# Attention in two layers of a four-layer network: k spread over 128 rows in one, another order on TensorE in the other

## What was changed

In layer 3 each head's k is kept alone in its own plane `k_one[g][:, h, :]` of 128 partitions, zero but for the head's 32. Four DMAs per group, issued by SyncE, spread `k_st` into it, and four zero fills on GpSimd come first. The score and maximum products of layer 3 contract over all 128 rows, with the whole `q_st` or `q_less` as the other operand. Its slot order on TensorE changes too: the first maximum pair comes ahead of the scores, `values` follows the second score, and the stacks come behind the fourth. `probs` of layer 3 holds only the columns in use. In layer 2 `LAG` goes from 1 to 2, the stack, transposes and projections come behind the second score, and `values` is cut in two column halves of 256, ahead of the third score and behind the fourth.

```diff
-    LAG = 2 if causal else 1
+    LAG = 2
@@ layer 3: operands
-        k_st = [sb(f"k_st{g}", [P, N], F32R) for g in range(G)]
+        k_st = [sb(f"k_st{g}", [P, N], F32R) for g in range(2 if causal else G)]
+        k_one = [sb(f"k_one{g}", [P, H4, N], F32R) for g in range(G)] if causal else None
-        probs = [sb(f"probs{i}", [P, H4, N]) for i in range(T)]
+        probs = [sb(f"probs{i}", [P, H4, N - P * i if causal else N]) for i in range(T)]
@@ def maximum, TensorE
+                if causal and n == 0:
+                    ub = 0 if kind == "ahead" else b + int(name[1] + 2 >= G)
+                    pe.wait_ge(k_in[ug], 16 * H4 * (ub + 1))
...
+                    if causal:
+                        last = pe.matmul(bank[:, i, 0:keys(qt)], q_st[ug][:, qt * P:(qt + 1) * P],
+                                         k_one[ug][:, h, 0:keys(qt)], start=True, stop=True)
@@ def scores, TensorE
+                if causal:
+                    last = pe.matmul(bank[:, rows(kt)], k_one[g][:, h, kt * P:(kt + 1) * P],
+                                     q_less[g % 2][:, rows(kt)], start=True, stop=True)
@@ body, TensorE
+                        if causal:
+                            if kt == 3:
+                                whole()
+                            if unit[0]:
+                                maximum(kind, b, *unit[0], "S", g, kt, 0)
+                            scores(kind, b, g, kt, 0)
+                            scores(kind, b, g, kt, 1)
+                            if value:
+                                values(*value, rows(value[4]), True, True)
+                            scores(kind, b, g, kt, 2)
+                            if causal and kt == 2:
+                                scores(kind, b, g, kt, 3)
+                            if unit[1]:
+                                maximum(kind, b, *unit[1], "S", g, kt, 1)
+                            if not (causal and kt == 2):
+                                scores(kind, b, g, kt, 3)
...
                         scores(kind, b, g, kt, 0)
                         if unit[0]:
                             maximum(kind, b, *unit[0], "S", g, kt, 0)
+                        scores(kind, b, g, kt, 1)
                         if kt == 0 and stacks:
                             stack(kind, b, "QS", g, *stacks)
                         if kt == 1 and stacks:
                             stack(kind, b, "KS", g, *stacks)
-                        if kt == 3:
-                            whole()
-                        scores(kind, b, g, kt, 1)
                         if kt == 2:
                             turn_maxima_and_out(...)
+                        whole()
+                        if value:
+                            values(*value, slice(0, N // 2), True, False)
                         scores(kind, b, g, kt, 2)
-                        if value:
-                            values(*value, 0)
                         if unit[1]:
                             maximum(kind, b, *unit[1], "S", g, kt, 1)
                         scores(kind, b, g, kt, 3)
                         if value:
-                            values(*value, 1)
-                        if kt < 2:
-                            whole()
+                            values(*value, slice(N // 2, N), False, True)
@@ GpSimd, ahead of the loop
+                    for g in range(G):
+                        pool.memset(k_one[g][:, :, :].bitcast(F32), 0.0).then_inc(k_zero, 1)
@@ SyncE
+                    score.done(sp, kind, b, "KS", job_g)
+                    for h in range(H4):
+                        sp.dma_start(k_one[ug][32 * h:32 * h + 32, h, :].bitcast(F32),
+                                     k_st[ug % 2][32 * h:32 * h + 32, :].bitcast(F32)).then_inc(k_in[ug], 16)
```

More of the change, by code:

```diff
@@ L1026, in act_jobs @@
                 job = [JOB_AT[g, kt]] if more and (g, kt) in JOB_AT else []
[L1027 to L1031, removed]
-                if kt == 3:
-                    names += job
-                names += [("E", g, kt, 1), ("E", g, kt, 2), ("E", g, kt, 3)]
-                if kt < 2:
-                    names += job
+                stack = [("QS", g)] if kt == 0 and stacks else [("KS", g)] if kt == 1 and stacks else []
+                exps = [("E", g, kt, h) for h in range(H4)]
+                if causal:
+                    names += (job if kt == 3 else []) + exps + stack + (job if kt < 2 else [])
+                else:
+                    names += exps[:2] + stack + job + exps[2:]
         return names
@@ L1043, in dve_jobs @@
                 unit = more or later(g, 1 if kt < 2 else 2)[0] == 0
[L1044 to L1049, removed]
+                turned = [("MO", g)] if kt == 2 else []
+                names += [("S", g, kt, 0)] if unit else []
+                names += [] if causal else turned
+                names += [("S", g, kt, 1)] if unit else []
+                names += turned if causal else []
         return names
@@ L1092, in attention @@
             mask_zero, mask_ready, silu_ready, gated, heads_done, sq_ready, ln_var, log_ready, rstd_ready, dve_ln, \
-                heads_ln, w_centred, past_only, pair_seen, probs_seen = (sem(n) for n in (
+                heads_ln, w_centred, past_only, pair_seen, probs_seen, k_zero = (sem(n) for n in (
                     "mask_zero", "mask_ready", "silu_ready", "gated", "heads_done", "sq_ready", "ln_var", "log_ready",
                     "rstd_ready", "dve_ln", "heads_ln", "w_centred", "past_only", "pair_seen",
-                    "probs_seen"))
+                    "probs_seen", "k_zero"))
+            k_in = [sem(f"k_in{g}") for g in range(G)]
         else:
@@ L1115, in rows, with weights @@
             return slice(kt * P if causal else 0, N)
[L1117 to L1121, removed]
+        def weights(kt, columns):
+            first = kt * P if causal else 0
+            return slice(columns.start - first, columns.stop - first)
         def keys(qt):
@@ L1260, in scores, with values @@
                 bank = open_score(kind, b, "E", g, kt, h)
[L1261 to L1266, removed]
+                if causal:
+                    last = pe.matmul(bank[:, rows(kt)], k_one[g][:, h, kt * P:(kt + 1) * P],
+                                     q_less[g % 2][:, rows(kt)], start=True, stop=True)
+                else:
+                    last = pe.matmul(bank[:, rows(kt)], k_st[g][32 * h:32 * h + 32, kt * P:(kt + 1) * P],
+                                     q_less[g % 2][32 * h:32 * h + 32, rows(kt)], start=True, stop=True)
+                last.then_inc(score.full, 1)
+            def values(kind, b, par, g, kt, columns, first, last_piece):
+                if first:
                     if kt == 0:
@@ L1271, in values @@
                     score.done(pe, kind, b, "E", g, kt, 3)
[L1272 to L1279, removed]
+                for h in range(H4):
+                    last = pe.matmul(pv[32 * h:32 * h + 32, columns], vaug[par][:, kt, H4 * g + h, :],
+                                     probs[kt][:, h, weights(kt, columns)], start=(kt == 0 and first),
+                                     stop=(kt == T - 1 and last_piece), skip_group_check=True)
+                if last_piece:
+                    last.then_inc(pv_round, 1)
             def ahead():
@@ L1336, in body @@
                         value = valued(kind, b, par, g, kt)
+                        if causal:
+                            if kt == 3:
[13 more added lines that the diff above has]
+                                scores(kind, b, g, kt, 3)
+                            if kt == 0 and stacks:
+                                stack(kind, b, "QS", g, *stacks)
+                            if kt == 1 and stacks:
+                                stack(kind, b, "KS", g, *stacks)
+                            if kt == 2:
+                                turn_maxima_and_out(kind, b, g, later(g, 1)[1] if group_behind(kind, g) else None,
+                                                    b * G + (g - 1) if group_before(kind, g) else None)
+                            if kt < 2:
+                                whole()
+                            continue
                         scores(kind, b, g, kt, 0)
@@ L1356, in body @@
                         if value:
-                            values(*value, 1)
-                        if kt < 2:
-                            whole()
+                            values(*value, slice(N // 2, N), False, True)
             def end():
                 for kt in range(T - LAG, T):
-                    values("last", NB - 1, 1, G - 1, kt, 0)
-                    values("last", NB - 1, 1, G - 1, kt, 1)
+                    values("last", NB - 1, 1, G - 1, kt, rows(kt), True, True)
                 turn_maxima_and_out("end", 0, 0, None, NB * G - 1)
@@ L1389, in high, with copy_stack @@
                 act.activation(hi[which][:, :], bank[:, :], ACT.Copy).then_inc(score.free, 1)
```

(71 more changed lines are left out.)

7 lines of the change are left out of this document (4 added, 3 removed).

## The program it belongs to

```python
# index 2, "second layer" of the change's title
qkv = jnp.einsum('bnd,ed->bne', z, W_qkv).reshape(b, n, 16, 3, 8).transpose(3, 0, 2, 1, 4)
q, kk, v = (qkv[0], qkv[1], qkv[2])
A = jax.nn.softmax(jnp.einsum('bhnd,bhmd->bhnm', q, kk) * scale, axis=-1)
out = jnp.einsum('bhnm,bhmd->bhnd', A, v)
# index 3, "third layer" of the change's title
k, q, v = _ln(k, kln_w, kln_b), _ln(q, qln_w, qln_b), v     # layer norm of each head
dot = jnp.einsum('bqhs,bkhs->bhqk', q, k) * scalefactor
dot = jnp.where(jnp.triu(jnp.ones((t, t), dtype=bool), k=1), -jnp.inf, dot)
out = jnp.einsum('bhqk,bkhs->bqhs', jax.nn.softmax(dot, axis=-1), v).reshape(b, t, e) @ Wu.T
```

## The kernel as it stood

| | |
|---|---|
| time, median of 3 runs | 2660.24 us (2654.26 to 2663.45) |
| the profiled execution's own time | 2647.61 us |
| its span in the profile | 2645.8 us |
| PE busy | 2328.4 us, 88% |
| DVE busy | 1769.6 us, 67% |
| ACT busy | 1386.5 us, 52% |
| POOL busy | 433.5 us, 16% |
| attention of layer 2, its score products | from about 590 to 1060 us |
| attention of layer 3, its score products | from about 2060 to 2570 us |

### One profiled run, no edit

One profiled execution on the slowest core, in us unless ns is written; L12 is line 12 of the kernel. 1 busy time (PEld: TensorE's weight loads), 2 busy tenths in 40 slices (PEclk: granted clock), 3 DMA queues, 4 the chain that ended last, 5 costly groups with the idle time before them and its releaser, 6 DMA issues. The chain is left out here.

```text
span 2645.8 us, 45201 instructions
## 1 busy us (share of the span) xinstructions
PE 2328.4 (88%) x13784; PEld 1557.0 (59%) x13784; DVE 1769.6 (67%) x4779; ACT 1386.5 (52%) x2519; POOL 433.5 (16%) x466
## 2 busy tenths in 40 slices
PE   5888788868888888899999999999995788888878
PEld 3444355533333333699999989999994344444437
DVE  5777888877777776665665656565566566566646
ACT  2444322226767676465555556555553456555544
POOL 1111243320000000100110100100001233233231
PEclk8999899979999999899999999999997667677769
DMA  3000000000000000200100000000000000000001
GB/s 80 0 0 0 1 0 0 0 0 1 1 1 0 0 0 1 65 0 0 32 1 0 12 22 0 0 0 1 0 0 0 1 1 1 2 1 2 1 1 32
DMA packets 16331, 17.47 MB, mean 7 GB/s; under 512 B 1969, under 2 KB 10814, under 8 KB 16190
## 3 DMA queue, kind: packets, MB, share of 16 engines
q1 hardware_dynamic: 12138, 12.38, 1.6%
q10 hardware_dynamic: 4052, 3.39, 0.5%
HBM read 13.67 MB, written 2.10 MB: 6 GB/s over the span
## 5 line engine op out<-in xcount | busy, mean ns | idle before, releaser
L1444 ACT ACTIVATE a_probs<-a_bank 128x512 f32<-128x512 f32 (+3 forms) x1024 | 484.0, 521 | 301.7 <-PE a_bank L1261 296.6
L1813 PE MATMUL moe_bank<-moe_w,moe_hT 128*128 128x128 f32 x4096 | 475.5, 276 | 0.0
L1813 PEld LDWEIGHTS moe_bank<-moe_w,moe_hT 128*128 128x128 f32 x4096 | 467.3, 192 | 2.5
L1865 ACT ACTIVATE moe_hT<-moe_bank,moe_b 128x512 f32<-128x512 f32 x512 | 349.6, 689 | 219.1 <-PE moe_bank L1804 215.5
L1261 PE MATMUL a_bank<-a_q_less,a_k_st 32*128 32x512 f32 (+3 forms) x1024 | 372.0, 481 | 63.4 <-ACT a_probs L1444 47.1
L1616 DVE TENSOR_REDUCE a_maxima<-a_best_scores 128x2 f32<-128x1024 f32 x256 | 303.4, 1222 | 107.1 <-PE a_best_scores L1241 106.5
L1612 DVE CUSTOM_DVE_ANT_0 a_best_scores<-a_best_scores,a_after_q 128x512 f32<-128x512 f32 (+3 forms) x512 | 237.8, 521 | 168.5 <-PE a_best_scores L1241 166.4
L1261 PEld LDWEIGHTS a_bank<-a_q_less,a_k_st 32*128 32x128 f32 x1024 | 165.1, 207 | 201.6 <-ACT a_probs L1444 137.9
L1989 DVE SCALAR_TENSOR_TENSOR all_xm<-moe_bank,moe_cw,all_xm 128x128 f32 x512 | 144.0, 344 | 208.2 <-PE moe_bank L1813 208.2
L1274 PE MATMUL a_bank<-a_probs,a_vaug 128*32 128x512 f32 (+3 forms) x2048 | 271.2, 607 | 1.3 <-ACT a_probs L1444 0.7
L128 POOL TENSOR_TENSOR all_ln_rstd<-all_ln_var,all_minus_half 128x4 f32<-128x4 f32 x75 | 77.3, 1031 | 1075.9 <-DVE all_ln_var L117 1074.6
(11 more groups left out here) (301 smaller groups left out, 3656.9 us busy)
## 6 DMA issues: line engine op xcount, KB each, us to landing
moe_w<-L_ffn_w SPq DMA_DIRECT2D x4, 1024.0 KB, 5.2
out<-all_x SPq DMA_DIRECT2D x8, 256.0 KB, 2.3
load_raw<-L_ffn_We SPq DMA_DIRECT2D x1, 512.0 KB
all_w<-L_ffn_w ACTq DMA_DIRECT2D x2, 256.0 KB
all_w_hidden<-L_attn_W_hidden ACTq DMA_DIRECT2D x1, 256.0 KB
load_raw<-L_attn_qkv_w SPq DMA_DIRECT2D x1, 192.0 KB
load_raw<-L_attn_W_qkv SPq DMA_DIRECT2D x1, 192.0 KB
load_raw_int<-L_ffn_w_gate SPq DMA_DIRECT2D x1, 192.0 KB, 11.8
```

Source lines behind the costliest of these rows:

```text
L1444: act.activation(probs[kt][:, h, rows(kt)], bank[:, rows(kt)], ACT.Exp, scale=SCALE)\
L1813: last = pe.matmul(bank[:, t * P:(t + 1) * P], hT[e % 2][:, f, t * P:(t + 1) * P], w2[wpar][:, e, f, :], start=(f == 0), stop=(f == F - 1))
L1865: act.activation(hT[e % 2][:, f, :], bank[:, :], ACT.Gelu, bias=b1[par][:, e * F + f:e * F + f + 1]).then_inc(to_act.free, 1)
```

## Expected

The prediction took TensorE to bound both attentions, in layer 3 at a low clock. From 2660 us it took 45 for layer 3 and 15 for layer 2 and added 5 for the start: 2605 us, range 2550 to 2670.

## Timing with the edit

Run time went down by 3.6%.

The changed kernel takes 2563.7 us (median of 10 runs, 2560.61 to 2569.63) against 2660.99 us (10 runs, 2650.48 to 2672.82): a ratio of 0.9635, 95% interval 0.9614 to 0.9656, or 97 us less. The profiled spans, 2558.7 against 2645.8 us, differ by 87 us, since the profiled execution of before (2647.61 us) is shorter than all those timed.

A forecast was written before the change was run, and what follows sets the result against it.

The forecast's parts named there:

- TensorE bounds both attentions: Attentions of layers 1 and 3: TensorE is busy 58 to 59 of 66 us, more than VectorE or ScalarE.
- The low clock is a sign of few rows, and 128 rows bring it to about 0.95: Layer 3: the 0.72 clock shows an array mostly unused; products over 128 rows should raise it to about 0.95.
- Layer 3: 45 us, all from that clock: Layer 3: a group takes 14.2 us instead of 15.6, 1.4 us less, times 32 groups: 45 us saved.
- Serial products cost 2.4 us a group: Layer 3: 10,240 columns a group take 4.8 us in a row; half was hidden before, so 2.4 us more.
- The start costs 5 us: Start of layer 3: the zero fills and the first spread by DMA lengthen it by about 5 us.
- Layer 2: 15 us from halving the product with v: Layer 2: halving this block lets ScalarE wait less for scores; 15 us taken as the gain.
- a bound of 70 us: Layer 2: most that halving the product with v could gain, 0.5 us a slot; VectorE and the order keep most.

## Looking back

### Why the prediction was right, and where its reason was not

The forecast was 2605 us, 55 us less; measured were 97 us less, 2563.7 us. The direction held and the size fell short. The main cause of the outcome is the new order of the work on TensorE. In layer 3 it brings 58 us by itself, with each head's products left on its own 32 of TensorE's 128 rows (its strip): that kernel took 2570.63 us, nearly the 2563.7 of the full change. In layer 2, where nothing but order, lag and the halved product changed, the change is worth 27 us. What decides is how the product with v stands among the scores: on strips, with that product moved one score later in layer 3 and nothing else, the kernel took 2636.6 us; with it in one piece instead of two halves in layer 2 of the changed kernel, 2620.57 us. The 128 rows are a second cure for layer 3, worth 39 us alone and 2 to 7 us beside the order.

- **TensorE bounds both attentions.** Held. Moving one product on TensorE alone, with no column more or less, moved the kernel by 66 us, and a swap that puts the maximum products of two heads beside the scores of the same two, so that four products share two strips in layer 2, moved it by 101.
- **The low clock is a sign of few rows, and 128 rows bring it to about 0.95.** The value held: layer 3 was granted 0.73 before and 0.96 after, 0.93 with the rows alone, and 0.63 with all its products on the same 32 rows, though TensorE was then busy 547 of 566 us. As a reason it was incomplete. Layer 2 of the kernel before also has its score products on 32 rows, with 512 columns each, and had 0.98. In layer 3 the clock falls behind an idle gap of TensorE of about 3 us in each batch, with 128 rows as well; the rows shorten the time at the low level behind it, in the same slot order from 25 us on average (10 to 37) to 5 (2 to 10).
- **Layer 3: 45 us, all from that clock.** This is the step that failed. The time was 60 us, and the sum gave the new order of layer 3 nothing. Measured by one profile each, layer 3 went from 548 to 491 us by the order alone, at a clock of only 0.81; to 509 us by the 128 rows alone; to 488.5 us by both. The rows' 39 us are near the 45 forecast, but beside the order they are worth 2 us in the trace and 7 in the medians (2570.63 against 2563.7, with runs from 2565.78 and up to 2569.63). Taking the order away from layer 3 and keeping the rows costs 22 us (2585.74 us).
- **Serial products cost 2.4 us a group.** Near, as far as the paces tell. At the high clock a group of 16 Exps took 16/1.36 = 11.8 us on strips in the new order and 16/1.15 = 13.9 us over 128 rows, 2.1 us more. The slope over 128 rows was (436 - 287) ns over 384 columns, 0.39 ns a column, where 0.47 was taken, so the group's 10,240 columns in a row take about 4.0 us instead of 4.8. In the new order this cost eats most of what the higher clock gives.
- **The start costs 5 us.** Near. From the first copy of q and k to the first Exp of layer 3 it took 38.6 us and takes 42.4 us. The fills are not in it: they take 7.4 us on GpSimd (1984.63 to 1992.01 us), long before the first spread starts at 2009.6 us. The spread is: TensorE waits for it once, 3.13 us, up to the first maximum product at 2013.66 us, and in no other place:

```profile
2013.66 1.19 PE L1240 MATMUL a_best_scores<-a_k_one,a_q_st 128*128 128x256 f32 x4 [3.13 <-DMA a_k_one<-a_k_st]
```

- **Layer 2: 15 us from halving the product with v.** The mechanism held, the term was mis-sized. With layer 2 undone the kernel took 2590.99 us, 27 us more than changed. With the product in one piece in its new place it took 2620.57 us, 57 us more. So halving is worth more than the layer's whole gain, and the new place with a whole product would have lost against before: 30 us in the medians, 16 in the spans (521.0 against 504.9 us). The forecast took a fifth of a bound of 70 us because VectorE and the order were thought to hold most of it; they did not.

The time lies inside the forecast's range partly by luck: two cures for the same wait were in the change, the sum counted one, and its 45 us stand for a gain that the other makes almost whole.

What is shown of the order: the place of the product with v, by 66 us in layer 3 on strips. The place of the transposes is worth 1 us in the medians. That four heads on four strips run at once is worth about 20 us in layer 3 on strips and 87 us or more in layer 2, by swapping which heads stand beside each other. Why the product's place is worth so much more in layer 3 than the shared strips is argued, not shown: one score later there are three rounds of strips in a slot instead of two, both other engines get their tiles later, and the clock falls to 0.73 with it. Not tried were the product's new place alone in the order of before, the same place over 128 rows, what the two slots of lag in layer 2 are worth alone, and whether the 32-row form without its DMAs and fills, which the new order would allow, takes less than 2570 us.

### What to carry to other kernels

Where products use strips of 32 rows, put four that use four different strips side by side and keep everything else out of that block; check with a swap of heads, which costs one line. Cutting or moving a long block on TensorE that stood between two tiles for other engines paid here even at the price of more instructions. Before a low clock is put down to one cause, look at what TensorE did just before it fell and at how long it stayed down. When a change has two parts that cure the same wait, test each alone: here 39 and 58 us made 60.

### What the runs showed of the hardware

In layer 3 the granted clock went with the rows in use and not with the busy time. With the same columns and order, 128 rows were granted 0.96 at 87% busy (338.38 of 388 us), each head's own strip 0.81 at 87%, and one strip for all heads 0.63 at 97%. The Trainium skill's page "TensorE: Matmul & The Clock Gate", Part 1, says that the chip sets this clock by how busy TensorE has lately been, with low as the default. By busy time alone the one-strip kernel would have the highest clock of the three, and the measurement decides against that.

Idle time shows in the clock as well. In layer 3 it fell to the low level behind gaps of TensorE of 3.46 us in the kernel before and 3.34 us with 128 rows in the same order. It was then low for 33 us and more on strips and for about 3 us over 128 rows. Rows are not all: the strips of layer 2, with 512 columns in every product, had 0.98 before, and the strips of layer 3 had 0.73, 0.81 or 0.73 by the order alone.

Products on different strips overlap almost fully: four of 512 columns started within 0.01 us and held TensorE for 0.44 us, against 0.66 us for the same four on two strips. Part 3 of the Trainium skill's page "TensorE: Matmul & The Clock Gate" says that small products in distinct row groups run at once; the trace agrees.

The clock moved with the packing too. In layer 2, with the same work, letting the four products of a block share two strips instead of using four took it from 0.94 to 0.82 in one trace and from 0.93 to 0.74 in another, while the layer grew by 87 and by 117 us.
